# Maxima of the coefficients two with a chunk, split one row group sooner, column transform ahead of the scales, last pyramid's levels interleaved

## The chip, the cores and the metric

The kernel runs on one core of one Trainium2 chip. The metric is the device time of one execution in microseconds (us), and the number that counts is the median of several runs. Engines are called as the profile calls them: PE (TensorE, matmuls), DVE (VectorE), ACT (ScalarE), POOL (GpSimd) and SP (the queue that issues most DMAs). Each engine takes its instructions in the order in which they were written; between engines only semaphores set an order.

## The reference, cut to what matters

Four layers, each with a residual, on x of shape (4, 32, 256, 256) in float32. `_gn` is a group norm over 16 groups of two channels.

```python
x = x + _L0_conv_ref(_gn(x), L0_conv_weight, L0_conv_bias)   # 3x3 convolution, 32 to 32 channels
x = x + _L1_conv_ref(_gn(x), L1_conv_coeff_real, L1_conv_coeff_imag, L1_conv_proj)  # 32x32 Fourier modes mixed over channels
x = x + _L2_conv_ref(_gn(x))   # 17x17 box mean
x = x + _L3_conv_ref(_gn(x))   # 3 levels of a wavelet pyramid, in the top left corner
```

## The kernel before

**First stage, image by image** (b = 0 to 3, up to about 550 us in the profile). An image lies in SBUF as 128 row pairs by 32 channels. The convolution runs over 16 chunks q of 16 columns: `scale(b, q)` (L909, DVE) applies the first norm to a chunk of the padded input and clears its border, ACT writes its fp16 high part (L640), POOL the rest as a low part (L827), PE adds 96 matmuls (L388 to L390), and `drain(q)` (L971, DVE) adds the result to the image. DVE's iteration q is `scale` of chunk q + 2, `drain(q)`, eight `bn_stats` of an eighth of the image (L977) and, with image 3, the maxima below. PE's chunk q waits for chunk q - 2 to be drained and for its own low part. Then PE transforms the image's rows in 16 groups n (L417), each copied to SBUF by ACT (L666, semaphore `a_ready`; from group 3 on PE waits for the copy of group n - 3), and 8 groups `ig` of columns (L443), which ACT and DVE split into two fp16 parts `XM` (L687, `modes_low`, L1028). In between DVE works out the second norm (`stats(1, b)`, L873 to L902).

**Coefficients.** With image 3, eight DMAs bring the mixing coefficients into the place of an older image, as 16 blocks m of 128 by 1024. They have to be scaled by their largest magnitude and split into two fp16 parts before the mix: `coef_max(m)` (L955, DVE) takes one block's maximum; L995 joins the 16 (`bound_ready` 1); PE turns the column of 128 maxima into a row (L432, after row group 0), DVE reduces it (L999, `bound_ready` 2), PE spreads it to all partitions (L435, after row group 1), DVE makes the factors (L1003 to L1010, `bound_ready` 3). Then ACT's `split_high(m)` (L648) and DVE's `split_low(m)` (L960) go through the blocks; `split_high(m)` waits for `split_low(m - 2)`, whose place it writes. The high parts of blocks 0 and 1 are kept elsewhere and copied at the end (L1052). `expand` (L1061, DVE; L840, POOL) lays out XM for the mix, and PE's 8 mix blocks `jg` follow (L485 to L487), the first when two halves of expand and all splits are done.

**Statistics' chain.** From the mixed modes DVE works out the third norm in closed form, in a row of dependent small instructions (L1118 to L1147) that end in the semaphore `scales_ready`. PE's `cols(0)` (L517, a column transform back) waits for it, then ACT's `columns_out(0)` (L731) applies the scales, PE's `cols(1)` and `spec(0)` (L526) follow, and DVE's `spec_add(0)` (L1162) adds the first channel.

**Third stage** (from about 617 us). Steps n = 0 to `STEPS`: in each, every engine does its part for one channel (spectrum added, two box sums, squares), and beside it the pyramid of the previous image, in groups m of four channels, 8 an image, a group every four steps. A part of a group with lag L stands in step 41 + 4m + L (`group_at`). The last image's groups m = 24 to 31 have no channel left beside them. The parts of a group, with their lags: DVE `columns_start` 0 (L1217), `columns_end` 1 (L1223, L1226, semaphore `uw_ready`), `right` 2 (L1235), `odd_rows` 6 (L1242), `pyramid_add` 11 (L1249); PE `rows1` 3 and 4 (L562), `low2` 6 and `low3` 7 (L569 to L571); ACT `first_out` 5 (L762), `second_out` 7 (L771, L772, L774), `third_out` 8 (L780, L781), `left` 4 and 6 (L788). They chain: `rows1` needs `columns_end`; `first_out` needs `rows1`; `odd_rows` and `low2` need `first_out`; `second_out` needs `low2`, and its third instruction (L774) `odd_rows`; `low3` needs `second_out`; `third_out` needs `low3`; `pyramid_add` needs `third_out` and both `left`. After m = 24, odd groups have buffers of their own. SP stores a group (1 MB) when `pyramid_add` is done.

## Time and profile before

| | us |
|---|---|
| median of 3 runs | 1135.93 |
| all runs | 1136.70, 1134.86, 1135.93 |
| the profiled execution | 1134.86 |
| its span in the profile | 1133.1 |
| busy: PE, DVE, ACT, POOL | 1016.2, 950.9, 620.4, 317.0 |

The profile is of the fastest of the three runs; 1.8 us of its time lie around the span. Busy times are means over stages with different limits, so the reading goes by stage: the coefficients of image 3 (from 446 to 555 us), the statistics' chain (606 to 619 us) and the last pyramid (1070 to 1133 us) are the three places that the change touches.

### The profile page before, as it was taken

Reading aid. Unit: us, or ns where it says so; the run is one execution under the profiler, and the core shown is the slowest. Engines: PE = TensorE matmul, PEld = TensorE weight load, DVE = VectorE, ACT = ScalarE, POOL = GpSimd, SP = SyncE. Lnnn points to the kernel's source line nnn. Section 1 sums busy time; section 2 is a strip of 40 time slices with the busy share of each in tenths; the row PEclk is TensorE's granted clock in tenths of the full one; section 3 lists DMA queues with packets and bytes.
Section 4 is the critical chain, followed back from the end, with each engine's and each line's share of the span. In section 5 each row is a group of like instructions: output and inputs, shape, how many; then the busy total and the mean of one; then the engine's idle time right before and its main releaser. Section 6 shows DMA issues by size and latency. Waiting matters only on the chain.

```text
span 1133.1 us, 28049 instructions
## 1 busy us (share of the span) xinstructions
PE 1016.2 (90%) x11330; PEld 919.6 (81%) x11330; DVE 950.9 (84%) x2130; ACT 620.4 (55%) x1271; POOL 317.0 (28%) x212
## 2 busy tenths in 40 slices
PE   0699999999999999999796999899989999899665
PEld 0699999999899999999785888687768877777443
DVE  7488868878688858997796788899999999999985
ACT  5333362325523362215463777677777777787664
POOL 0244014430344014430230444323323232233000
PEclk9999999999999999998897999999999999999999
DMA  9665088614874099500007000003444333441244
GB/s 385 254 240 175 1 326 325 232 48 185 347 257 144 1 364 342 183 0 1 1 2 297 1 1 2 1 10 104 149 150 131 138 128 129 146 150 75 112 186 185
DMA packets 27452, 167.40 MB, mean 148 GB/s; under 512 B 3168, under 2 KB 3296, under 8 KB 11872
## 3 DMA queue, kind: packets, MB, share of 16 engines
q1 hardware_dynamic: 23904, 141.04, 34.2%
q10 hardware_dynamic: 3456, 25.17, 5.4%
q8 instruction: 54, 0.88, 0.3%
q14 instruction: 38, 0.31, 0.1%
HBM read 107.47 MB, written 58.72 MB: 147 GB/s over the span
## 4 chain that ended last, share of the span: by engine, by line
PE 52%; DVE 36%; ACT 6%; issue 4%; DMA 1%; POOL 1%; SPq 0%; DVEq 0%; ACTq 0%
PE ps L388 9%; PE ps L389 9%; PE ps L390 9%; PE ps L417 6%; DVE conv_mem L1166 4%; DVE x L1171 4%; PE ps L526 4%; DVE x L1162 4%; PE ps L538 4%; DVE work L1217 3%; DVE work L1223 3%; DVE x L1249 3%; DVE x L1235 2%; PE ps L551 2%; DVE bst L863 2%
## 5 line engine op out<-in xcount | busy, mean ns | idle before, releaser
L388 PE MATMUL ps<-Whi,conv_mem 128*128 128x128 f16 x2048 | 344.7, 219 | 9.0 <-DVE conv_mem L949 6.6
L389 PE MATMUL ps<-Wlo,conv_mem 128*128 128x128 f16 x2048 | 344.6, 219 | 0.0
L390 PE MATMUL ps<-Whi,conv_mem 128*128 128x128 f16 x2048 | 344.6, 219 | 0.0
L847 POOL TENSOR_TENSOR conv_mem<-x,conv_mem 128x512 f16<-128x512 f32 x128 | 148.5, 1160 | 311.9 <-ACT conv_mem L738 311.9
L388 PEld LDWEIGHTS ps<-Whi,conv_mem 128*128 128x128 f16 x2048 | 201.0, 98 | 9.6 <-DVE conv_mem L949 6.8
L389 PEld LDWEIGHTS ps<-Wlo,conv_mem 128*128 128x128 f16 x2048 | 201.0, 98 | 0.0
L390 PEld LDWEIGHTS ps<-Whi,conv_mem 128*128 128x128 f16 x2048 | 201.0, 98 | 0.0
L827 POOL TENSOR_TENSOR conv_mem<-conv_mem 128x1161 f16<-128x1161 f32 x31 | 71.9, 2320 | 235.7 <-ACT conv_mem L640 197.2
L526 PE MATMUL ps<-cst,work 128*128 128x256 f32 x512 | 137.0, 391 | 0.0
L538 PE MATMUL ps<-boxm,conv_mem 128*128 128x256 f16 x1024 | 133.6, 274 | 0.0
L971 DVE SCALAR_TENSOR_TENSOR x<-ps,small,x 128x1024 f32<-128x1024 f32 x64 | 82.1, 1283 | 53.8 <-PE ps L390 53.6
L538 PEld LDWEIGHTS ps<-boxm,conv_mem 128*128 128x128 f16 x1024 | 100.6, 98 | 27.6 <-issue 0.3
L738 ACT ACTIVATE conv_mem<-x 128x512 f16<-128x512 f32 x128 | 80.3, 627 | 76.3 <-DVE x L1162 76.3
L417 PE MATMUL ps<-cst,x 128*128 128x128 f32 x1024 | 120.8, 279 | 0.0
L417 PEld LDWEIGHTS ps<-cst,x 128*128 128x128 f32 x1024 | 117.6, 194 | 0.4 <-issue 0.4
L827 POOL TENSOR_TENSOR conv_mem<-work,conv_mem 128x1161 f16<-128x1161 f32 x32 | 75.6, 2362 | 115.9 <-ACT conv_mem L640 115.9
L1166 DVE TENSOR_TENSOR conv_mem<-ps,conv_mem 128x512 f16<-128x512 f32 x128 | 87.4, 683 | 21.1 <-ACT conv_mem L745 21.0
L977 DVE BATCH_NORM_STATS2 bst<-x 128x6 f32<-128x128 f32 x512 | 104.3, 277 | 0.0
L526 PEld LDWEIGHTS ps<-cst,work 128*128 128x128 f32 x512 | 94.0, 193 | 11.4
L1162 DVE SCALAR_TENSOR_TENSOR x<-x,bst,ps 128x512 f32<-128x512 f32 x128 | 94.6, 739 | 8.6 <-PE ps L526 8.0
L640 ACT ACTIVATE conv_mem<-work 128x1161 f16<-128x1161 f32 x32 | 37.6, 1174 | 117.0 <-PE ps L390 97.9
L551 PEld LDWEIGHTS ps<-boxm,conv_mem 128*128 128x128 f16 x1024 | 68.5, 98 | 39.6 <-issue 29.4
(213 smaller groups left out, 1905.5 us busy)
## 6 DMA issues: line engine op xcount, KB each, us to landing
x<-x_pairs SPq DMA_DIRECT2D x32, 1024.0 KB, 6.4
out<-x SPq DMA_DIRECT2D x32, 1024.0 KB, 4.9
x_dram<-x ACTq DMA_DIRECT2D x24, 1024.0 KB, 7.7
x<-x_dram SPq DMA_DIRECT2D x24, 1024.0 KB, 6.4
conv_mem<-x_blocks SPq DMA_DIRECT2D x32, 580.5 KB, 3.8
work<-x_blocks SPq DMA_DIRECT2D x32, 580.5 KB, 3.9
x<-coeff SPq DMA_DIRECT2D x8, 1024.0 KB, 8.3
cst<-const SPq DMA_DIRECT2D x1, 1282.0 KB, 22.0
```

The lines of the kernel that those rows point to most:

```text
L388: mm(o, xh, Whi[:, d, :], start=d == 0, stop=False)
L389: mm(o, xh, Wlo[:, d, :], start=False, stop=False)
L390: last = mm(o, xl, Whi[:, d, :], start=False, stop=d == 3)
L417: last = mm(ps[:, 4 + n % 3, 128 * cc:128 * cc + 128], X[h][:, 4 * c4 + cc, r, 128 * wh:128 * wh + 128], fh[:, r, :], start=r == 0, stop=r ...
L526: last = mm(ps[:, n % 2, 256 * r:256 * r + 256], U[n // 2 % 4][:, 128 * r:128 * r + 128], c("g")[:, W * (n % 2):W * (n % 2) + W], start=Tr ...
L538: last = mm(ps[:, 2 + n % 2, 256 * wh:256 * wh + 256], x[n % 4][:, r, 128 * wh:128 * wh + 128], bv[:, r, :], start=r == 0 and x is xhi, st ...
L551: last = mm(ps[:, 4, 256 * r + lo_:256 * r + hi_], t[n % 4][:, wh, 128 * r:128 * r + 128], bw[:, wh, lo_:hi_], start=wh == 0 and t is thi, ...
L827: gp.tensor_tensor(flat[0], flat[1], flat[2], ALU.subtract).then_inc(S["lo_ready"], 1)
L847: gp.tensor_tensor(xlo[n % 4].rearrange("p r w -> p (r w)"), X[1 - n // C % 2][:, n % C, :, :].rearrange("p r w -> p (r w)"), xhi[n % 4].r ...
L977: last = v.bn_stats(bst1[:, g, eighth, :], pair.rearrange("p c r w -> p (c r) w"))
L1162: v.scalar_tensor_tensor(image(n), image(n), factor(0, n), ps[:, n % 2, :], ALU.mult, ALU.add).then_inc(S["spec_added"], 1)
L1166: v.tensor_tensor(tlo[n % 4].rearrange("p h s -> p (h s)"), ps[:, 2 + n % 2, :], thi[n % 4].rearrange("p h s -> p (h s)"), ALU.subtract).t ...
```

## The change

Four edits. First, DVE takes two maxima with each of the chunks 9 to 13 of image 3, one with chunk 14 and none with chunk 15, so that block 15's maximum and L995 stand ahead of `drain(15)`. Second, ACT splits block n - 2 after row group n (before: n - 3), and the tail is arranged anew: `split_low(13)` right after `fix_dc`, 14 and 15 among the first mode groups, the two copies after mode group 4. Third, PE's `cols(0)` no longer waits for `scales_ready` but only for what reads its PSUM bank; `scales_ready` is given after scales 0 and 1, and scales 2, 4 and 3 come behind it. Fourth, `group_at` has a lag of its own for the last image's groups.

```diff
+        def group_at(step, lag, last_lag):
+
+            for at, first, end in ((lag, 0, 8 * (B - 1)), (last_lag, 8 * (B - 1), 8 * B)):
+                m = step - at - 41
+                if m >= 0 and m % 4 == 0 and first <= m // 4 < end:
+                    return m // 4
+            return None
...
-            pe.wait_ge(S["scales_ready"], 1)
+            pe.wait_ge(S["px_read"], 8)
...
             cols(0)
+
+            pe.wait_ge(S["scales_ready"], 1)
             cols(1)
...
-                m = group_at(n, 7)
+                m = group_at(n, 7, 9)
                 if m is not None:
                     low3(m)
...
-                    if not more and n >= 3:
-                        split_high(n - 3)
+                    if not more and n >= 2:
+                        split_high(n - 2)
...
-                    if not more and ig % 2 and ig < 6:
-                        split_high(13 + ig // 2)
+                    if not more and ig in (1, 3):
+                        split_high(14 + ig // 2)
...
-                for lag, stage in ((5, first_out), (7, second_out), (8, third_out)):
-                    m = group_at(n, lag)
+                for lag, last_lag, stage in ((5, 5, first_out), (7, 8, second_out), (8, 10, third_out)):
+                    m = group_at(n, lag, last_lag)
...
-                    m = group_at(n, 4 + 2 * half)
+                    m = group_at(n, 4 + 2 * half, 6 + half)
                     if m is not None:
                         left(m, half)
...
                     if not more and q >= 4:
-                        coef_max(q - 4)
-                        if 12 <= q < 15:
-                            coef_max(q)
-                if not more:
-                    link(coef_max(15))
-                    v.tensor_reduce(small[:, 20:21], small[:, 32:48], AX.X, ALU.max).then_inc(S["bound_ready"], 1)
+                        for m in (((0,), (1,), (2,), (3,), (4,), (5, 6), (7, 8), (9, 10), (11, 12), (13, 14), (15,), ()))[q - 4]:
+                            last = coef_max(m)
+                    if not more and q == 14:
+                        link(last)
+                        v.tensor_reduce(small[:, 20:21], small[:, 32:48], AX.X, ALU.max).then_inc(S["bound_ready"], 1)
...
                     fix_dc()
+                    split_low(13)
                     for ig in range(8):
                         modes_low(ig)
-                        if ig in (2, 4, 6):
-                            split_low(12 + ig // 2)
-
-                    dve.wait_ge(S["split_low"], 16)
-                    for m in range(2):
-                        v.tensor_copy(w_high(m), early_high[m]).then_inc(S["split_low"], 1)
+                        if ig in (1, 3):
+                            split_low(14 + ig // 2)
+                        elif ig == 4:
+
+                            dve.wait_ge(S["split_low"], 16)
+                            for m in range(2):
+                                v.tensor_copy(w_high(m), early_high[m]).then_inc(S["split_low"], 1)
...
             v.tensor_scalar(scales[:, 0], tmp2[:, 2], XB, None, ALU.mult)
+            link(v.scalar_tensor_tensor(tmp2[:, 3], scales[:, 5], -1.0, tmp2[:, 2], ALU.mult, ALU.mult))
+            v.tensor_scalar(scales[:, 1], tmp2[:, 3], c("first"), None, ALU.mult).then_inc(S["scales_ready"], 1)
+            dve.wait_ge(S["scales_ready"], 1)
+
             v.tensor_scalar(scales[:, 2], tmp2[:, 2], 1.0 / (BOX * BOX), None, ALU.mult)
-            link(v.scalar_tensor_tensor(tmp2[:, 3], scales[:, 5], -1.0, tmp2[:, 2], ALU.mult, ALU.mult))
-            v.tensor_scalar(scales[:, 1], tmp2[:, 3], c("first"), None, ALU.mult)
-            link(v.reciprocal(scales[:, 4], scales[:, 0]))
+            v.reciprocal(scales[:, 4], scales[:, 0])
             link(v.tensor_tensor(tmp2[:, 3], scales[:, 0], scales[:, 0], ALU.mult))
-            v.tensor_scalar(scales[:, 3], tmp2[:, 3], EPS, None, ALU.mult).then_inc(S["scales_ready"], 1)
-            dve.wait_ge(S["scales_ready"], 1)
+            link(v.tensor_scalar(scales[:, 3], tmp2[:, 3], EPS, None, ALU.mult))
...
-                for lag, stage in ((0, columns_start), (1, columns_end), (2, right), (6, odd_rows), (11, pyramid_add)):
-                    m = group_at(n, lag)
+                for lag, last_lag, stage in ((0, 0, columns_start), (1, 1, columns_end), (2, 2, right), (6, 7, odd_rows), (11, 11, pyramid_add)):
+                    m = group_at(n, lag, last_lag)
```

What this does to the order of instructions, at three places (the changed kernel's line numbers are 3 to 7 higher).

DVE at the end of image 3's chunks, before, from the maxima with chunk 13 (`small<-x`; x holds the coefficients there) to the factors; `x<-ps,small,x` is a drain:

```order
L955 TENSOR_REDUCE small<-x 128x1 x2
L971 SCALAR_TENSOR_TENSOR x<-ps,small,x 128x64x16
L977 BN_STATS bst<-x 128x6 x8
L955 TENSOR_REDUCE small<-x 128x1 x2
L971 SCALAR_TENSOR_TENSOR x<-ps,small,x 128x64x16
L977 BN_STATS bst<-x 128x6 x8
L955 TENSOR_REDUCE small<-x 128x1 x2
L995 TENSOR_REDUCE small<-small 128x1
L977 BN_STATS bst<-x 128x6 x8
L999 TENSOR_REDUCE small<-ps 1x1
L977 BN_STATS bst<-x 128x6 x8
L1003 TENSOR_SCALAR small<-ps 128x1
```

The same stretch of DVE in the changed kernel, from the maxima with chunk 13:

```order
L960 TENSOR_REDUCE small<-x 128x1 x2
L976 SCALAR_TENSOR_TENSOR x<-ps,small,x 128x64x16
L982 BN_STATS bst<-x 128x6 x8
L960 TENSOR_REDUCE small<-x 128x1
L1000 TENSOR_REDUCE small<-small 128x1
L976 SCALAR_TENSOR_TENSOR x<-ps,small,x 128x64x16
L982 BN_STATS bst<-x 128x6 x16
L1004 TENSOR_REDUCE small<-ps 1x1
L982 BN_STATS bst<-x 128x6 x8
L1008 TENSOR_SCALAR small<-ps 128x1
```

Four maxima have gone from here to the chunks 9, 10 and 11, and L995 (now L1000) stands ahead of the last drain and not behind it.

DVE from the low splits (`x<-x,small`) over the mode groups' low parts (`work<-ps,pcol,work`) to the first expand (`conv_mem<-work`), before:

```order
L960 SCALAR_TENSOR_TENSOR x<-x,small 128x1024 x10
L1024 TENSOR_SCALAR ps<-ps,pcol 32x2
L1028 SCALAR_TENSOR_TENSOR work<-ps,pcol,work 128x16x8 x3
L960 SCALAR_TENSOR_TENSOR x<-x,small 128x1024
L1028 SCALAR_TENSOR_TENSOR work<-ps,pcol,work 128x16x8 x2
L960 SCALAR_TENSOR_TENSOR x<-x,small 128x1024
L1028 SCALAR_TENSOR_TENSOR work<-ps,pcol,work 128x16x8 x2
L960 SCALAR_TENSOR_TENSOR x<-x,small 128x1024
L1028 SCALAR_TENSOR_TENSOR work<-ps,pcol,work 128x16x8
L1052 COPY x<-conv_mem 128x1024
L1052 COPY x<-work 128x1024
L1061 COPY conv_mem<-work 32x128x8 x4
```

And changed:

```order
L965 SCALAR_TENSOR_TENSOR x<-x,small 128x1024 x10
L1029 TENSOR_SCALAR ps<-ps,pcol 32x2
L965 SCALAR_TENSOR_TENSOR x<-x,small 128x1024
L1033 SCALAR_TENSOR_TENSOR work<-ps,pcol,work 128x16x8 x2
L965 SCALAR_TENSOR_TENSOR x<-x,small 128x1024
L1033 SCALAR_TENSOR_TENSOR work<-ps,pcol,work 128x16x8 x2
L965 SCALAR_TENSOR_TENSOR x<-x,small 128x1024
L1033 SCALAR_TENSOR_TENSOR work<-ps,pcol,work 128x16x8
L1059 COPY x<-conv_mem 128x1024
L1059 COPY x<-work 128x1024
L1033 SCALAR_TENSOR_TENSOR work<-ps,pcol,work 128x16x8 x3
L1068 COPY conv_mem<-work 32x128x8 x4
```

The last split stands behind four mode groups and not seven, the two copies behind five, and nothing but mode groups is left ahead of expand.

ACT in the last pyramid, before, from `second_out(30)` to `second_out(31)`:

```order
L771 ACTIVATE conv_mem<-ps 128x256
L772 ACTIVATE work<-ps 32x4x64
L774 ACTIVATE work<-ps 32x4x64
L780 ACTIVATE work<-ps 16x4x32
L781 ACTIVATE work<-ps 16x4x32
L788 ACTIVATE x<-x,bst 128x4x128
L762 ACTIVATE work<-ps,bst 128x256 x2
L788 ACTIVATE x<-x,bst 128x4x128
L771 ACTIVATE conv_mem<-ps 128x256
L772 ACTIVATE work<-ps 32x4x64
L774 ACTIVATE work<-ps 32x4x64
```

And changed, the same parts:

```order
L776 ACTIVATE conv_mem<-ps 128x256
L777 ACTIVATE work<-ps 32x4x64
L779 ACTIVATE work<-ps 32x4x64
L767 ACTIVATE work<-ps,bst 128x256 x2
L785 ACTIVATE work<-ps 16x4x32
L786 ACTIVATE work<-ps 16x4x32
L793 ACTIVATE x<-x,bst 128x4x128 x2
L776 ACTIVATE conv_mem<-ps 128x256
L777 ACTIVATE work<-ps 32x4x64
L779 ACTIVATE work<-ps 32x4x64
```

Before, `third_out(30)` (L780, L781) and half of `left(31)` come ahead of `first_out(31)` (L762); changed, `first_out(31)` (L767) comes right behind `second_out(30)`, and both halves of `left(31)` behind `third_out(30)`. On PE `rows1` of a group was cut in two around `low3` of the group before; now all of `rows1` stands ahead of it. DVE's order in the last pyramid is the same in both kernels.

## Rows read from the trace of the kernel before

**Rows 1.** Timeline, DVE, image 3's chunks: start, length, instruction [idle, releaser].

```profile
473.34 1.28 DVE L971 SCALAR_TENSOR_TENSOR x<-ps,small,x 128x1024 f32<-128x1024 f32 x1 [0.37 <-PE ps L390]
...
476.09 1.20 DVE L955 TENSOR_REDUCE small<-x 128x1 f32<-128x1024 f32 x1
...
489.42 1.28 DVE L971 SCALAR_TENSOR_TENSOR x<-ps,small,x 128x1024 f32<-128x1024 f32 x1 [0.36 <-PE ps L390]
...
496.02 1.28 DVE L971 SCALAR_TENSOR_TENSOR x<-ps,small,x 128x1024 f32<-128x1024 f32 x1
...
501.03 1.27 DVE L971 SCALAR_TENSOR_TENSOR x<-ps,small,x 128x1024 f32<-128x1024 f32 x1
...
516.26 0.16 DVE L1003 TENSOR_SCALAR small<-ps 128x1 f32<-128x1 f32 x1 [1.70 <-PE ps L435]
```

**Rows 2.** Timeline, POOL, low part of image 3's chunk 14.

```profile
490.73 2.40 POOL L827 TENSOR_TENSOR conv_mem<-work,conv_mem 128x1161 f16<-128x1161 f32 x1 [3.12 <-ACT conv_mem L640]
```

**Rows 3.** Timeline, PE, image 3's row groups 0 to 3 and the bound.

```profile
505.30 2.00 PE L417 MATMUL ps<-cst,x 128*128 128x128 f32 x16
...
511.34 0.59 PE L432 MATMUL ps<-cst,small 128*1 128x128 f32 x2 [4.04 <-DVE small L995]
...
511.86 3.78 PE L417 MATMUL ps<-cst,x 128*128 128x128 f32 x16
...
516.08 3.88 PE L417 MATMUL ps<-cst,x 128*128 128x128 f32 x32
```

**Rows 4.** Timeline, three engines, from the coefficients' split to the first mix block.

```profile
530.34 1.15 ACT L648 ACTIVATE x<-x,small 128x1024 f16<-128x1024 f32 x1 [0.33 <-DVE x L960]
...
531.79 1.11 ACT L648 ACTIVATE x<-x,small 128x1024 f16<-128x1024 f32 x1
...
543.44 1.28 DVE L960 SCALAR_TENSOR_TENSOR x<-x,small 128x1024 f16<-128x1024 f32 x1 [0.50 <-ACT x L648]
...
546.90 0.35 DVE L1028 SCALAR_TENSOR_TENSOR work<-ps,pcol,work 128x128 f16<-128x128 f32 x1 [0.94 <-ACT work L687]
...
552.83 4.67 DVE L1061 COPY conv_mem<-work 32x1024 f16<-32x1024 f16 x4
...
555.29 0.27 PE L485 MATMUL ps<-conv_mem,x 128*128 128x128 f16 x1 [5.12 <-DVE conv_mem L1061]
...
560.37 2.00 PE L496 MATMUL ps<-conv_mem,boxm 128*128 128x256 f16 x8
```

**Rows 5.** Stretches: us, busy of PE, PEld, DVE, ACT, POOL; PE clock, DMA, GB/s.

```profile
557.00:559.00 2.00, 2.00 (x22) 2.00 (x20) 0.57 (x2) 0.00 (x0) 0.22 (x1) 0.50 0.03 8
...
1082.00:1100.00 18.00, 12.40 (x60) 9.10 (x59) 16.05 (x26) 11.71 (x27) 0.00 (x0) 1.00 0.43 175
```

**Rows 6.** Timeline, three engines, end of the statistics' chain.

```profile
612.56 0.25 DVE L1144 TENSOR_SCALAR bst<-bst,cst 128x64 f32<-128x64 f32 x1
...
613.91 1.19 PE L517 MATMUL ps<-cst,work 128*128 128x256 f32 x2 [6.34 <-DVE bst L1147]
...
615.21 0.56 ACT L731 ACTIVATE work<-ps,bst 128x256 f32<-128x256 f32 x1 [4.80 <-PE ps L517]
```

**Rows 7.** Timeline, DVE, the last image's pyramid.

```profile
1082.79 1.21 DVE L1217 SCALAR_TENSOR_TENSOR work<-x 128x1024 f32<-128x1024 f32 x1
...
1088.07 1.21 DVE L1217 SCALAR_TENSOR_TENSOR conv_mem<-x 128x1024 f32<-128x1024 f32 x1
...
1098.51 0.42 DVE L1242 COPY work<-work 64x512 f32<-64x512 f32 x1 [0.89 <-ACT work L762]
...
1104.64 0.42 DVE L1242 COPY work<-work 64x512 f32<-64x512 f32 x1 [0.89 <-ACT work L762]
...
1123.04 0.42 DVE L1242 COPY work<-work 64x512 f32<-64x512 f32 x1 [4.39 <-ACT work L762]
...
1127.42 1.29 DVE L1249 TENSOR_TENSOR x<-x,work 64x512 f32<-64x512 f32 x2 [2.64 <-ACT work L781]
```

**Rows 8.** Page, part 6, stores: issues, KB each, median us to landing.

```profile
out<-x SPq DMA_DIRECT2D x32, 1024.0 KB, 4.9
```

More of the change, by code:

```diff
@@ L272, in build @@
         STEPS = 41 + 4 * 8 * B + 11
-        def group_at(step, lag):
-            m = step - lag - 41
-            return m // 4 if m >= 0 and m % 4 == 0 and m // 4 < 8 * B else None
+        def group_at(step, lag, last_lag):
[4 more added lines that the diff above has]
+            return None
         def image_of_stats(step, at):
@@ L594, in _ @@
                 for half in range(2):
-                    m = group_at(n, 3 + half)
+                    m = group_at(n, 3 + half, 3 + half)
                     if m is not None:
                         rows1(m, half)
-                m = group_at(n, 6)
+                m = group_at(n, 6, 6)
                 if m is not None:
```

## The prediction

> **What bounds the kernel now.** I read first the chain of waits, then the timelines of the three places that the diff touches, engine by engine, and the granted clock over them. In the chunks of image 3 PE sets the pace: DVE waits 0.36 us for it in every chunk [rows 1]. At their end that turns round: PE stands still for 4.04 us until the 16 maxima are joined, and comes back at half its clock, since row group 1 takes 3.78 where two groups together then take 3.88 [rows 3]. Up to the first mix block the end is set by DVE's queue: PE waits 5.12 for its expand [rows 4]. In the statistics' chain PE starts its column transform only when the last scale is there, and ACT waits for that [rows 6]. In the last pyramid DVE waits 0.89 in a group for ACT's `first_out`, and at its end 4.39 and 2.64 [rows 7]. What lies between these places doesn't change; each us won at one of them is a us of the end, unless the next engine takes its place. That is what the parts below look at.
>
> **Maxima.** A chunk takes PE (489.42 - 473.34) / 3 = 5.36, and DVE 5.00 of own work with one maximum [rows 1]. Drain and `bn_stats` are 476.09 - 473.34 = 2.75; with two maxima they are 501.03 - 496.02 = 5.01, so a maximum is 1.13. With two, a chunk costs DVE 6.13, and 6.60 where chunk 15's borders are cleared (496.02 - 489.42) [rows 1]. So DVE falls behind by 0.77 a chunk from chunk 9 on. Its own work from 473.34: three chunks of 6.13 and one of 6.60 put `drain(13)` at 498.3; 5.0 more, `drain(14)` at 503.3; 2.75 and one maximum and the joining, 0.2, put `bound_ready` 1 at 507.4. It was 511.3 before [rows 3]. The lag reaches PE: a chunk's low part lands 490.73 + 2.40 - 489.42 = 3.7 behind the drain two chunks before it [rows 1, 2]. Chunk 14's lands at 491.7 + 3.7 = 495.4 where PE is free at 494.8, and chunk 15's at 498.3 + 3.7 = 502.0 where PE is free at 500.8. PE thus loses 0.7 and 1.2 and ends the chunks at 507.4 (505.3 before). Then group 0, 2.0 [rows 3]; the bound is there, 0.5; group 1 at the full clock, 1.9; it ends at 511.8. DVE meanwhile has `drain(15)` and two sets of `bn_stats`, 2.75 + 1.5, and L999, 0.3, to 511.9; PE's L435 takes 0.5, and group 2 starts at about 512.5. Before, it was 516.08 [rows 3]. **3.5 won**: 5.9 of standing and half clock go, 2 come back as stalls of the chunks, and the rest is what DVE still has to do.
>
> **Splits.** From group 2 on all is as before until `split_high(5)`, which now stands one row group sooner, but waits for `split_low(3)` in either kernel (idle 0.33 [rows 4]), so it starts at the same distance from group 2. New is that the copy of row group 8 stands behind it and no longer ahead. `split_high(5)` starts 530.34 - 516.08 = 14.3 behind the start of group 2 [rows 3, 4], and with 1.45 for it and the copy (531.79 - 530.34) the copy ends at about 15.8. PE needs it for group 11, which starts nine groups of 1.85 behind group 2, at 16.6. Behind that ACT goes on at 1.45 a group against PE's 1.85, and has caught up by group 15. So PE isn't stopped, by a margin of some 0.8. At the end of the groups ACT is a block further on than before: block 12's low split (543.44 [rows 4]) comes 1.1 sooner, one row group of 1.85 less the 0.75 that the split gets ready behind PE's pace. From there to expand it was 9.4 [rows 4], in which DVE waited 0.94 for ACT's mode groups; these now find DVE at work on a split. The two copies still stand ahead of expand, only elsewhere: they win nothing by themselves. Together **2.0**. Ends for both parts: 3.5, if the new late copies eat what the splits win, and 6.5, if further small waits of ACT and DVE go too. I take 5.5, the sum, as its terms are rows of the same instructions.
>
> **The clock at the first mix block.** It ran at 1.2 of 2.4 GHz (granted clock 0.50 [rows 5]): 560.37 - 555.29 = 5.1 [rows 4], where 2.5 would do. PE's idle time ahead of it shrinks from 5.12 to about 3.2, for behind the fifth mode group's low part, which PE's last mode group waits for, DVE has only two copies, three small parts and its half of expand. Whether the clock falls in 3.2 no row shows: it had fallen behind the 4.04 of rows 3, and did not fall in the last pyramid, whose PE is idle for 5.6 of 18 us in short pieces (clock 1.00 [rows 5]). Ends -0.5 (it falls, and comes back later) and 2.4; I take **1.0**, nearer to the fall, as 3.2 is nearer to 4.04.
>
> The Trainium skill, TensorE: Matmul & The Clock Gate, section What's actually happening, says that "the default state is throttled, and activity releases the throttle", so that a block after a pause begins slow whenever the pause was long enough. By that alone this term would be 0 and the sum 1.0 less.
>
> **Statistics' chain.** `columns_out(0)` started at 615.21, behind L1147, `cols(0)` and its 1.19 [rows 6]. Now it needs L1144, which without L1142 (0.1) ahead of it ends at 612.7 [rows 6]; `cols(0)` is then long done, since it waits only for what DVE and ACT read before L1119's sums. 615.21 - 612.75 = **2.4**. The four instructions that moved behind, about 1.1, lie under `cols(1)` and `spec(0)`, which DVE awaits for over 3 us; without that cover they'd cost 1.1. Ends 1.9 and 3.0, as PE runs at half clock here and may get the full one a little sooner or later.
>
> **Last pyramid.** Where DVE doesn't wait, a group takes 1088.07 - 1082.79 = 5.28; with the wait 1104.64 - 1098.51 = 6.13 [rows 7]. ACT's old ring of `first_out`, `second_out`, `third_out`, `left` with PE's two levels in it is that 6.13. Now `first_out(m + 1)` follows `second_out(m)` at once, and the two levels of neighbouring groups overlap; In 18 us, 2.9 groups of 6.13, ACT is busy for 11.7 and PE for 12.4 [rows 5], so about 4.0 and 4.2 a group, both under 5.28. DVE's order is unchanged, so DVE paces. Its waits up to `odd_rows(30)`, one of 0.72 and four of 0.89, go: 4.3. Behind that, `odd_rows(31)` follows 2.0 after `odd_rows(30)` (L774, then `first_out(31)`) and not 6.13, which is another 4.1; and from `odd_rows(31)` to the last add it is 4.4 + 0.3 (1127.42 - 1123.04 [rows 7], plus a half of `left(31)` that now stands in between). **8.0**. The stores come closer together, but one lands 4.9 behind its issue [rows 8], less than a group, and the last one is issued some 4 behind the one before, so that it may be late by up to 1. Ends 6.0 and 8.5.
>
> **Sum.** 5.5 + 1.0 + 2.4 + 8.0 = 16.9. The profiled execution is 1134.86 (span 1133.1), so 1118.0; it lies 1.07 under the median of the runs, and against that the time is **1119.0**. With all low ends it is 10.9 won or 1125.0, with all high ends 20.4 or 1115.5.
>
> **Rivals.** *A ring of its own in the pyramid.* `third_out(m)` and both `left` now stand behind `first_out(m + 1)`, which needs DVE's `columns_end(m + 1)`; `second_out` stands behind both `left`. If ACT so comes late for DVE's `odd_rows` again, the 4.3 stay lost: 1123.3. Against it, ACT would have 1.2 to spare in each group. 8%.
>
> *The stalls cost clock.* If the 0.7 and 1.2 ahead of chunks 14 and 15 make the clock fall, chunk 15 takes 5.4 more, and the first row groups up to 3.7: 1124 to 1128. For it speaks that row group 1 ran at half clock behind 4.04 of idleness [rows 3]; against it that the last pyramid's PE, with 5.6 of 18 us idle in short pieces, was granted the full clock [rows 5]. 6%. The Trainium skill's page named above asks, in its section Why this matters for your kernels, to leave no long pauses between bursts of matmuls; it speaks for this rival only if these pauses count as long.
>
> *The change does not do what it says.* The levels of neighbouring groups do not overlap, for PE's `low2(m + 1)` stands behind `low3(m)` and so behind `second_out(m)`, and ACT's ring keeps its 6.13; the stalls of the chunks give back all of the 3.5. Left are the scales: 1133.5. Against it, `second_out(m)` is now done before `first_out(m + 1)` starts. 3%.
>
> *Slower.* ACT's copies of the row groups stand behind splits that wait for DVE, and PE's group n waits for the copy of group n - 3. The margin is 0.8. Beyond it PE is stopped in each of groups 11 to 15; if it loses its clock there too, these groups cost 1.9 more each, 9.5, the mode groups behind them at half clock 6, and the stops some 1.3 each, 6.5: 22 together, which is 1141. It decides against the change only from 16.9 on, that is if the clock goes for groups and modes both. 3%.
>
> **Chances.** The forecast 80%, the pyramid's ring 8%, the clock 6%, not doing what it says 3%, slower 3%. The range takes the bounds of the sum and reaches to the pyramid's rival and into the clock's: 1115.0 to 1125.0. About 0.2% (2.3 us) is what a measurement of this kernel can tell from no change. Faster by more 94%, within it 3%, slower 3%: only the fourth and the fifth case are not faster.
>
> **What would show it.** PE's wait ahead of L432 near zero, and group 1 as short as its neighbours; pauses of PE of about 0.7 and 1.2 ahead of the last two chunks; group 2 some 3.5 sooner; ACT's copy of row group 8 late, but no PE pause at group 11; expand about 5.5 and spec about 9 sooner than before; a period of 5.28 in the last pyramid with no wait ahead of `odd_rows` but for the last group. A period near 6.13, or half clock in row groups 0 to 15, would prove it wrong.

## The result, and the profile after

| | before | after |
|---|---|---|
| median of 3 runs, us | 1135.93 | 1120.18 |
| all runs, us | 1136.70, 1134.86, 1135.93 | 1120.53, 1119.54, 1120.18 |
| the profiled execution, us | 1134.86 | 1120.53 |
| its span, us | 1133.1 | 1118.7 |

The ratio is 0.9855, with a 95% interval of 0.9841 to 0.9869: 15.75 us faster by the medians, where 16.9 had been forecast. The profiled executions differ by 14.3, since the one of before is the fastest of its three and the one of after the slowest. Already `drain(9)` of image 3, ahead of every changed instruction, comes 0.73 later in the profile of after (474.07 against 473.34 in [rows 1]); so the times below are compared as distances between two instructions of one profile.

**Chunks of image 3.** Timeline of DVE in the kernel after: start, length, instruction [idle before, releaser].

```profile
474.07 1.28 DVE L976 SCALAR_TENSOR_TENSOR x<-ps,small,x 128x1024 f32<-128x1024 f32 x1 [0.37 <-PE ps L394]
...
492.53 1.28 DVE L976 SCALAR_TENSOR_TENSOR x<-ps,small,x 128x1024 f32<-128x1024 f32 x1
...
499.14 1.28 DVE L976 SCALAR_TENSOR_TENSOR x<-ps,small,x 128x1024 f32<-128x1024 f32 x1
...
508.12 0.17 DVE L1000 TENSOR_REDUCE small<-small 128x1 f32<-128x16 f32 x1
508.34 1.29 DVE L976 SCALAR_TENSOR_TENSOR x<-ps,small,x 128x1024 f32<-128x1024 f32 x1
...
512.64 0.26 DVE L1004 TENSOR_REDUCE small<-ps 1x1 f32<-1x128 f32 x1
```

A chunk with two maxima takes DVE (492.53 - 474.07) / 3 = 6.15, the one with chunk 15's border 6.61, and DVE no longer waits for PE. (Chunks 13 to 15 have three maxima where they had six, so three have gone to the chunks 9 to 11, not four.) PE pays for that in windows of the same kernel (length, busy PE, PEld, DVE, ACT, POOL, clock, DMA share, GB/s); the next rows are those of the first mix block and of the last pyramid.

```profile
495.50:501.00 5.50, 4.73 (x85) 4.69 (x85) 5.22 (x12) 1.17 (x1) 1.28 (x2) 1.00 0.01 1
501.00:507.00 6.00, 5.07 (x92) 4.90 (x90) 6.00 (x18) 0.00 (x0) 1.64 (x1) 1.00 0.00 0
490.00:520.00 30.00, 27.79 (x387) 26.89 (x385) 27.79 (x83) 7.25 (x9) 8.15 (x3) 1.00 0.00 1
551.00:552.00 1.00, 1.00 (x20) 1.00 (x19) 1.00 (x1) 0.00 (x0) 0.96 (x2) 0.99 0.00 0
552.00:555.00 3.00, 3.00 (x32) 3.00 (x30) 0.15 (x2) 0.00 (x0) 0.98 (x1) 0.50 0.02 5
1082.00:1100.00 18.00, 15.84 (x75) 11.97 (x74) 17.57 (x27) 14.70 (x35) 0.00 (x0) 1.00 0.52 213
```

PE stands still for 0.77 ahead of chunk 14 and for 0.93 ahead of chunk 15, and the granted clock stays at 1.00 from 490 to 520. On PE's timeline the bound is now there when it is asked for:

```profile
508.14 2.00 PE L421 MATMUL ps<-cst,x 128*128 128x128 f32 x16
510.08 0.38 PE L436 MATMUL ps<-cst,small 128*1 128x128 f32 x2
510.38 2.05 PE L421 MATMUL ps<-cst,x 128*128 128x128 f32 x16
512.95 0.38 PE L439 MATMUL ps<-small,cst 1*128 1x1 f32 x2 [0.52 <-DVE small L1004]
513.26 3.84 PE L421 MATMUL ps<-cst,x 128*128 128x128 f32 x32
...
520.88 18.11 PE L421 MATMUL ps<-cst,x 128*128 128x128 f32 x160
```

Where [rows 3] had 4.04 of idleness and a row group of 3.78, there is now no wait ahead of L436, one of 0.52 for DVE's L1004 ahead of L439, and a group of 2.05. Group 2 starts 39.19 behind `drain(9)` (513.26 - 474.07), before 42.74. The 160 matmuls from 520.88 on are row groups 6 to 15 without a pause.

**Splits and first mix block.** ACT's `split_high(5)` and copy of row group 8, DVE's first expand, PE's first mix block:

```profile
527.63 1.15 ACT L653 ACTIVATE x<-x,small 128x1024 f16<-128x1024 f32 x1 [2.29 <-DVE x L965]
528.69 0.60 ACT L671 ACTIVATE work<-ps 128x256 f32<-128x256 f32 x1
...
548.14 3.95 DVE L1068 COPY conv_mem<-work 32x1024 f16<-32x1024 f16 x4
...
550.89 0.22 PE L489 MATMUL ps<-conv_mem,x 128*128 128x128 f16 x1 [3.57 <-POOL conv_mem L845]
...
554.99 2.00 PE L500 MATMUL ps<-conv_mem,boxm 128*128 128x256 f16 x8
```

Expand comes 74.07 behind `drain(9)`, before 79.49 (552.83 in [rows 4]). PE's pause ahead of the mix is 3.57, before 5.12, and it now ends with POOL's half of expand, not DVE's. The block begins at the full clock (0.99) and loses it only at about 552 (windows above): it takes 4.10, before 5.08.

**Statistics' chain.** DVE's last of the two scales that are waited for, and ACT's first column output:

```profile
607.10 0.26 DVE L1150 TENSOR_SCALAR bst<-bst,cst 128x64 f32<-128x64 f32 x1
...
607.39 0.56 ACT L736 ACTIVATE work<-ps,bst 128x256 f32<-128x256 f32 x1 [2.35 <-DVE bst L1150]
```

In [rows 6] PE's L517 and its 1.19 stood between the scales and ACT. Now ACT starts as the scale ends.

**Last pyramid.** DVE:

```profile
1087.04 1.21 DVE L1225 SCALAR_TENSOR_TENSOR work<-x 128x1024 f32<-128x1024 f32 x1
...
1102.87 1.21 DVE L1225 SCALAR_TENSOR_TENSOR conv_mem<-x 128x1024 f32<-128x1024 f32 x1
...
1108.56 0.42 DVE L1250 COPY work<-work 64x512 f32<-64x512 f32 x1 [0.33 <-ACT work L767]
1109.01 1.29 DVE L1257 TENSOR_TENSOR x<-x,work 64x512 f32<-64x512 f32 x2
1113.10 1.28 DVE L1257 TENSOR_TENSOR x<-x,work 64x512 f32<-64x512 f32 x2 [2.80 <-ACT work L786]
```

The period is (1102.87 - 1087.04) / 3 = 5.28, DVE is busy for 17.57 of 18 us (16.05 in [rows 5]), and the waits of 0.89 are gone. `odd_rows(31)` waits 0.33 where [rows 7] had 4.39.

### The profile page after: what moved, and what is told of

Its sections match the earlier page's. It is cut to its first block, busy times and chain, and to the rows that moved or that the text cites. A ratio compares the mean times of both kernels' runs of the same rounds, so it can differ in the third digit from the quotient of the medians.

```text
span 1118.7 us, 28050 instructions
## 1 busy us (share of the span) xinstructions
PE 1017.4 (91%) x11330; PEld 920.7 (82%) x11330; DVE 950.6 (85%) x2130; ACT 618.9 (55%) x1271; POOL 316.7 (28%) x212
## 4 chain that ended last, share of the span: by engine, by line
PE 50%; DVE 39%; ACT 4%; issue 4%; POOL 1%; DMA 1%; SPq 0%; DVEq 0%; ACTq 0%; POOLq 0%
PE ps L392 9%; PE ps L393 9%; PE ps L394 9%; PE ps L421 6%; DVE conv_mem L1174 5%; PE ps L529 4%; DVE x L1179 4%; DVE x L1170 4%; PE ps L541 4%; DVE x L1257 4%; DVE work L1225 4%; DVE work L1231 3%; DVE x L1243 3%; DVE bst L982 2%; PE ps L554 2%
## 5 line engine op out<-in xcount | busy, mean ns | idle before, releaser
L554 PE MATMUL ps<-boxm,conv_mem 128*128 128x136 f16 x1024 | 81.8, 223 | 20.2 <-DVE x L1179 19.7
```

Of the source, the lines that this page charges most:

```text
L554: last = mm(ps[:, 4, 256 * r + lo_:256 * r + hi_], t[n % 4][:, wh, 128 * r:128 * r + 128], bw[:, wh, lo_:hi_], start=wh == 0 and t is thi, ...
```

## The experiments

Each kernel was timed beside the kernel before, in 5 to 11 runs (the kernel after in 3); ratios are to that, with 95% intervals. "By the medians" compares the medians of the table. The table takes five distances from each profile's timelines: **A** from `drain(9)` to DVE's first expand, **B** from that expand to ACT's first read of mix block 0, **C** from that read to `columns_out(0)`, **D** the third stage's second image (`columns_start(8)` to `columns_start(16)`), **E** from `columns_start(24)` to the last add.

| kernel | A | B | C | D | E | median, us | ratio, interval |
|---|---|---|---|---|---|---|---|
| before | 79.49 | 7.78 | 54.60 | 122.75 | 57.15 | 1135.93 | |
| e1_pyramid | 80.10 | 7.78 | 54.61 | 122.87 | 49.15 | 1128.25 | 0.9927 (0.9914 to 0.9941) |
| e2_maxima | 75.90 | 6.71 | 55.01 | 122.65 | 58.35 | 1132.65 | 0.9972 (0.9962 to 0.9982) |
| e3_chain | 80.19 | 7.78 | 52.14 | 122.69 | 57.16 | 1134.46 | 0.9987 (0.9978 to 0.9996) |
| e4_splits | 78.11 | 7.25 | 54.62 | 124.28 | 58.34 | 1134.86 | 0.9988 (0.9979 to 0.9997) |
| g1_act_order | 80.19 | 6.58 | 55.14 | 122.67 | 57.19 | 1133.83 | 0.9979 (0.9970 to 0.9988) |
| g2_pe_order | 80.15 | 7.78 | 54.60 | 122.89 | 62.87 | 1142.32 | 1.0050 (1.0036 to 1.0063) |
| after | 74.07 | 7.10 | 52.15 | 124.20 | 49.32 | 1120.18 | 0.9855 (0.9841 to 0.9869) |
| f1_right_pool | 74.08 | 7.96 | 52.17 | 124.10 | 48.96 | 1118.69 | 0.9842 (0.9826 to 0.9857) |
| f2_keep_clock | 74.07 | 5.63 | 52.16 | 124.08 | 49.34 | 1116.90 | 0.9828 (0.9814 to 0.9841) |
| h1_keep_more | 74.08 | 5.63 | 52.17 | 122.72 | 49.16 | 1115.12 | 0.9815 (0.9802 to 0.9828) |
| h2_fewer_maxima | 71.96 | 6.92 | 52.64 | 122.84 | 49.16 | 1116.19 | 0.9830 (0.9816 to 0.9844) |
| h3_half_right | 74.07 | 7.25 | 52.17 | 122.68 | 48.84 | 1118.45 | 0.9851 (0.9835 to 0.9867) |
| h4_all | 74.07 | 5.63 | 52.18 | 122.67 | 46.69 | 1112.39 | 0.9794 (0.9780 to 0.9809) |

**The four parts one by one.** The theory was that each pays at its own place and that they add up.

```diff
-                m = group_at(n, 7)
+                m = group_at(n, 7, 9)
...
-                for lag, stage in ((5, first_out), (7, second_out), (8, third_out)):
+                for lag, last_lag, stage in ((5, 5, first_out), (7, 8, second_out), (8, 10, third_out)):
...
-                    m = group_at(n, 4 + 2 * half)
+                    m = group_at(n, 4 + 2 * half, 6 + half)
```

> The kernel before with the lags of the last image's pyramid alone. Theory (the four parts are priced one by one and add up): 7.8 us faster, all of it behind the first group of the last pyramid, whose period falls from 6.13 to 5.28 us. Rival 1 (the ring between VectorE and ScalarE closes another way when the tail is reached from the old start): about 4 us, the period at 5.7. Rival 2 (some of the 7.8 belongs to the run and not to the lags): under 7 us.

E falls by 8.0, and B, C and D stay; the kernel is 7.7 us faster. The period is 5.28, so the ring was no property of the later start.

```diff
-                        coef_max(q - 4)
-                        if 12 <= q < 15:
-                            coef_max(q)
...
+                        for m in (((0,), (1,), (2,), (3,), (4,), (5, 6), (7, 8), (9, 10), (11, 12), (13, 14), (15,), ()))[q - 4]:
+                            last = coef_max(m)
+                    if not more and q == 14:
...
```

> The kernel before with the maxima two with a chunk alone. Theory: row group 2's copy comes 3.6 us sooner, and the kernel is 3.6 us faster, as TensorE's pauses of 0.8 and 0.9 us ahead of the last two chunks cost nothing more than themselves. Rival 1 (what is won ahead of group 2 is lost again in the row groups, since the splits still stand one group later): 1.5 to 2.5 us. Rival 2 (the pauses cost the clock): under 1 us.

A falls by 3.6 against the profile of before and by 4.2 against the four others whose code is unchanged there (80.10 to 80.19). Group 2 itself starts 39.19 behind `drain(9)`, 42.75 in those four as in the kernel before; the 0.6 by which these two differ lies behind it. The kernel is 3.3 us faster; E, in which nothing was changed, was 1.2 longer in this profile, which the part on the clock explains. By A rivals 1 and 2 fall.

```diff
-            pe.wait_ge(S["scales_ready"], 1)
+            pe.wait_ge(S["px_read"], 8)
...
             cols(0)
+
+            pe.wait_ge(S["scales_ready"], 1)
             cols(1)
...
+            v.tensor_scalar(scales[:, 1], tmp2[:, 3], c("first"), None, ALU.mult).then_inc(S["scales_ready"], 1)
...
```

> The kernel before with the two scales ahead of the other three and the first column transform ahead of the wait for them alone. Theory: 2.4 us faster, the first column output of the third stage 2.4 us sooner, the half clock around it unmoved. Rival 1 (the two scales alone do it, the column transform was hidden): 1.2 us. Rival 2 (the matmul ahead of the scales shifts the stretch at half clock onto the third stage's start): under 1 us.

C falls by 2.46, as the theory has it. The time, 1.5 us faster, has an interval of 0.5 to 2.5 us that reaches just to it; the size rests on the profile.

```diff
-                    if not more and n >= 3:
-                        split_high(n - 3)
+                    if not more and n >= 2:
+                        split_high(n - 2)
...
+                    split_low(13)
...
```

> The kernel before with the splits a row group sooner, and the end of the splits among the mode groups, alone. Theory: the expansion ahead of the mix starts about 2 us sooner and the first mix block 2 us, so 2.0 us faster, or up to 3 us where the shorter pause ahead of the mix shortens the half clock too. Rival 1 (VectorE was not late with the splits, the copies of the row groups are now later by one split each and TensorE waits for them): 0 to 1 us slower. Rival 2 (without the earlier group 2 the splits have no earlier bound to start from and win nothing): within 0.5 us of the kernel before.

A falls by 1.4 (2.0 against the other unchanged ones): the splits win without an earlier bound, and by A both rivals fall. The kernel is 1.1 us faster (0.3 to 2.4, which by itself would leave the second rival standing), while D and E, unchanged, were 1.5 and 1.2 longer in this profile. In A, e2 and e4 together give 3.6 + 1.4 = 5.0, the kernel after 5.4. The four ratios add up to 0.0126 below one (each by about 0.0009 to 0.0014 uncertain), the kernel after lies 0.0145 below: they add up within the intervals.

**Which half of the pyramid's edit does it?** ScalarE's lags without TensorE's, and TensorE's without ScalarE's; both edits are shown against the kernel after.

```diff
-                m = group_at(n, 7, 9)
+                m = group_at(n, 7, 7)
```

> The kernel before with ScalarE's and VectorE's new lags in the last image's pyramid, TensorE's order as it was. Theory (neither half of the edit wins alone): low3 of a group still stands ahead of the second half of the next group's rows1, and ScalarE's first_out of that group now stands behind second_out, so the two form a ring of second_out 1.1, low3 1.2, rows1's half 1.2, first_out 1.0, low2 1.2 or third_out with left 2.1: a period of 6 to 6.6 and 0 to 3 us slower than before. Rival (ScalarE's order alone is what held the ring): period 5.3, 7.7 us faster.

```diff
-                for lag, last_lag, stage in ((5, 5, first_out), (7, 8, second_out), (8, 10, third_out)):
+                for lag, last_lag, stage in ((5, 5, first_out), (7, 7, second_out), (8, 8, third_out)):
...
-                    m = group_at(n, 4 + 2 * half, 6 + half)
+                    m = group_at(n, 4 + 2 * half, 4 + 2 * half)
```

> The kernel before with TensorE's new lag of low3 in the last image's pyramid, ScalarE's and VectorE's as they were. Theory: ScalarE's third_out of a group still stands ahead of the next group's first_out and waits for low3, so the ring of second_out, low3, third_out, left, first_out and low2 stays at 5.8 to 6.2: within 2 us of the kernel before. Rival (TensorE's order alone is what held the ring): period 5.3, 7.7 us faster.

Neither wins the 7.7, so both rivals fall; the sizes of the theory were off in both, and for ScalarE's order the direction too. With it alone a group takes 5.87 (6.13 before), and the kernel is 2.7 us faster than the median of 1136.55 of the kernel before beside it, where 0 to 3 slower was expected. E shows nothing of that, but this profile has half clock at the start of the last pyramid, as those of e2_maxima and e4_splits have; against their 58.35 it is 1.2 shorter. With TensorE's order alone a group takes 6.42 and the kernel is 5.8 us slower, by the same median, where 2 at most was expected. PE, and then ACT, in that kernel:

```profile
1096.72 0.72 PE L573 MATMUL ps<-work,cst 128*128 128x256 f32 x2 [2.39 <-ACT work L766]
```

```profile
1094.37 0.27 ACT L784 ACTIVATE work<-ps 16x128 f32<-16x128 f32 x1 [1.55 <-PE ps L575]
1094.65 0.27 ACT L785 ACTIVATE work<-ps 16x128 f32<-16x128 f32 x1
1094.82 0.80 ACT L792 ACTIVATE x<-x,bst 128x512 f32<-128x512 f32 x1
1095.65 1.02 ACT L766 ACTIVATE work<-ps,bst 128x256 f32<-128x256 f32 x2
```

`third_out` waits 1.55 for `low3`, which now comes later; behind it stand `left` and `first_out` of the next group, for which PE's `low2` waits 2.39. Each engine's new order takes the other's for granted.

**Is it VectorE's own work that delays the end of the chunks?** One maximum a chunk, over 11 of the 16 blocks.

```diff
+            v.memset(small[:, 32:48], 0.0)
...
-                        for m in (((0,), (1,), (2,), (3,), (4,), (5, 6), (7, 8), (9, 10), (11, 12), (13, 14), (15,), ()))[q - 4]:
+                        for m in (((0,), (1,), (2,), (3,), (4,), (5,), (7,), (9,), (11,), (13,), (15,), ()))[q - 4]:
```

> The kernel after without the second maximum in each of the chunks 9 to 13: the bound is taken over 11 of the 16 blocks. Theory (VectorE's own work of 6.15 a chunk is what delays the end of the chunks, and TensorE's pauses of 0.8 and 0.9 us come from it): the chunks keep TensorE's 5.36, the last drain comes 2.0 us sooner after that of chunk 9, and row group 2 and the whole kernel 2.0 us sooner than after. Rival 1 (the five maxima fit into VectorE's slack, and the pauses have another cause): no change. Rival 2 (once VectorE is free, TensorE's row groups 0 and 1 and the two steps of the bound set the time of group 2): 0.5 to 1 us.

A falls by 2.1 below the kernel after, as forecast. By the medians it is 4.0 us faster than after; the 1.4 by which D was longer in the profile of after may be part of that.

**The clock.** Matmuls that nothing reads, in the pause ahead of the first mix block and in two of the statistics' chain.

```diff
                 if jg == 0:
+                    pe.wait_ge(S["box_in"], 16)
+                    for _ in range(28):
+                        mm(ps[:, 7, 0:256], pick[:, 0, :], boxm[:, 0:256], start=True, stop=True)
                     pe.wait_ge(S["split_low"], 18)
...
+            for _ in range(18):
+                mm(ps[:, 1, 0:256], pick[:, 0, :], boxm[:, 0:256], start=True, stop=True)
             pe.wait_ge(S["groups_ready"], 1)
...
             cols(0)
+            for _ in range(44):
+                mm(ps[:, 7, 0:256], pick[:, 0, :], boxm[:, 0:256], start=True, stop=True)
```

> The kernel after, with matmuls whose results nothing reads in TensorE's pauses ahead of the first mix block (28) and in the statistics' chain (18 and 44). Theory (the half clock of both places comes from the pause ahead of it): the first mix block runs at the full clock and ends 1.7 us sooner, the first spectra and box sums of the third stage too, up to 2 us; 2 to 3.7 us faster than the kernel after, near 1117. Rival 1 (the half clock comes at these places whatever stands there): same time. Rival 2 (the extra matmuls end late and keep TensorE from its work): slower by up to 1 us.

Windows of this kernel, in the columns above:

```profile
552.00:555.00 3.00, 3.00 (x34) 2.11 (x32) 1.60 (x6) 1.60 (x6) 0.61 (x1) 1.00 0.00 0
604.00:613.00 9.00, 7.59 (x49) 6.11 (x48) 5.11 (x15) 3.96 (x7) 2.31 (x3) 1.00 1.01 425
```

In the kernel after the same windows have a clock of 0.50. B falls by 1.47, and from `columns_out(0)` to `spec_add(0)` it is 2.36 (607.91 - 605.55) where the kernel after has 3.73. By the medians it is 3.3 us faster than after, and the intervals only touch; both rivals fall. The Trainium skill, TensorE: Matmul & The Clock Gate, section What's actually happening, says that activity releases the throttle; these two windows, at 1.00 with the pauses filled, agree.

```diff
+                if image_of_stats(n, 10) is not None and n < C * B + 3:
+                    pe.wait_ge(S["tlo_ready"], n - 2)
+                    for _ in range(28):
+                        mm(ps[:, 2 + (n - 1) % 2, 0:256], pick[:, 0, :], boxm[:, 0:256], start=True, stop=True)
                 if 3 <= n < C * B + 3:
                     box2(n - 3)
```

The last run's matmuls are in this kernel too.

> The kernel after with the unread matmuls of the run before, and 28 more in TensorE's pause of 3.3 to 3.5 us at the start of images 2, 3 and 4 of the third stage, where VectorE works out the norm. Theory (the half clock behind each of these pauses is what makes an image's time differ from run to run, 120.7 or 121.9 for the first, 122.7 or 124.2 for the second): the first three images take no more than the shorter of these, the chip gives the full clock throughout, and the time is 2 to 5 us under that of the run before, near 1113. Rival 1 (VectorE paces these stretches, so TensorE's clock there costs nothing): within 1 us of the run before. Rival 2 (the extra matmuls keep TensorE from box2): 1 to 3 us slower than the run before.

The clock is 1.00 behind these pauses too: first the kernel after, then this one, each from 5.3 behind `columns_start(8)` (us, busy PE, clock, DMA share, GB/s).

```profile
838.00:844.00 6.00, 4.45 (x17) 0.56 0.12 52
```

```profile
833.00:839.00 6.00, 5.71 (x47) 1.00 0.16 64
```

D is 122.72 and the first image 119.69 (120.68 in the kernel after). By the medians it is 1.8 us under the run before, by the ratios 1.5; the intervals overlap, so theory and rival 1 aren't told apart by the time.

The profiles together tell them apart, as far as D goes. At the start of the second image PE stands still for about 3.3 in every kernel whose pause is not filled. Behind that the clock is at half for 7 us in the four profiles with a D of 124.08 to 124.28, and for 3.5 at most in the ten with 122.65 to 122.89. Two of them, the kernel after and h2_fewer_maxima:

```profile
836.00:848.00 12.00, 8.66 (x43) 0.72 0.23 94
834.00:846.00 12.00, 8.66 (x53) 0.86 0.27 104
```

A long stretch at half clock thus goes with 1.4 us more, as the theory has it, and a short one with nothing, as rival 1 has it. E differs in the same way. The clock over 12 us from about 2 behind `columns_start(24)` on, in the kernel before, e2_maxima, g1_act_order and the kernel after:

```profile
1072.00:1084.00 12.00, 7.82 (x38) 1.00 0.28 115
1069.00:1081.00 12.00, 9.11 (x31) 0.72 0.27 110
1073.00:1085.00 12.00, 9.44 (x30) 0.72 0.27 111
1066.00:1078.00 12.00, 9.45 (x32) 0.72 0.26 109
```

In the old order E is 57.15 at the full clock and 58.35 behind the half clock; in the new order it is 49.15 (e1_pyramid, whose clock there is 1.00) and 49.32 (after). So the new order also takes in nearly all of what the half clock costs here.

**What paces the last pyramid now?** Its right halves taken from DVE, all to GpSimd or half of them to ScalarE.

```diff
+            pool.wait_ge(S["norm_ready"], B)
+            for m in range(8 * (B - 1), 8 * B):
+                k, g = m // 8, m % 8
+                pool.wait_ge(S["uw_ready"], m + 1)
+                for gi in range(2 * g, 2 * g + 2):
+                    xo = X[1 - k % 2][:, 2 * gi:2 * gi + 2, :, 128:W].rearrange("p c r w -> p (c r) w")
+                    last = gp.tensor_scalar(xo, xo, norms[k % 2][:, 2, gi:gi + 1], norms[k % 2][:, 3, gi:gi + 1], ALU.mult, ALU.add)
+                last.then_inc(S["right_added"], 1)
...
+                if m >= 8 * (B - 1):
+                    return
```

> The kernel after, with the last image's right halves scaled by GpSimd instead of VectorE. Theory (VectorE's own work of 5.28 a group paces the last pyramid): 1.0 goes from each group of VectorE's, and ScalarE paces next with about 4.5 a group; about 5 us faster than the kernel after, near 1115. Rival 1 (GpSimd's two instructions take over 2.2 us each and are late for the stores, or slow VectorE down where both run): same time or up to 5 us slower. Rival 2 (the stores set the end, not VectorE): under 1 us.

1.0 of work went from DVE's group and the period fell by 0.2, to 5.09 (1092.70 to 1102.87 in two). DVE, then POOL:

```profile
1081.10 0.56 DVE L1261 COPY work<-work 64x512 f32<-64x512 f32 x1 [1.34 <-issue]
...
1087.62 1.21 DVE L1234 SCALAR_TENSOR_TENSOR work<-x 128x1024 f32<-128x1024 f32 x1
1088.86 1.59 DVE L1240 TENSOR_TENSOR work<-work,x 128x1016 f32<-128x1016 f32 x1
...
1091.03 1.75 DVE L1268 TENSOR_TENSOR x<-x,work 64x512 f32<-64x512 f32 x2
```

```profile
1079.85 1.52 POOL L861 TENSOR_SCALAR x<-x,bst 128x512 f32<-128x512 f32 x2 [4.16 <-DVE work L1243]
1085.54 3.85 POOL L861 TENSOR_SCALAR x<-x,bst 128x512 f32<-128x512 f32 x2 [4.16 <-DVE conv_mem L1243]
```

POOL's pair takes 1.52 where DVE stands still and 3.85 where it works; DVE's addition in `columns_end` takes 1.59 beside it and 1.22 without, the two of `pyramid_add` 1.75 and 1.28: 0.8 together, which is what the period lacks. In the group where POOL's pair takes 1.52, DVE's copy starts 1.34 late instead. That is rival 1. The time is not told apart from the kernel after.

```diff
+            def right_half(m):
+                k, gi = m // 8, 2 * (m % 8) + 1
...
+                act.activation(xo, xo, ident, bias=norms[k % 2][:, 3, gi:gi + 1], scale=norms[k % 2][:, 2, gi:gi + 1])
...
+                m = group_at(n, 4, 4)
+                if m is not None and m >= 8 * (B - 1):
+                    right_half(m)
...
-                for gi in range(2 * g, 2 * g + 2):
+                for gi in range(2 * g, 2 * g + (1 if m >= 8 * (B - 1) else 2)):
```

> The kernel after with one of the two right halves of every group of the last image scaled by ScalarE, ahead of the group's first_out, instead of by VectorE. Theory (VectorE's own work paces the last pyramid, and ScalarE has 0.6 to spare in each group): a group takes 4.8 instead of 5.28, 3.3 us faster than after. Rival 1 (first_out comes later by ScalarE's 0.8 and VectorE waits for it again): 5.3 to 5.5 a group, the same time or 1 us slower. Rival 2 (the stores set the end): under 1 us.

DVE's `columns_start` in this kernel:

```profile
1085.26 1.21 DVE L1235 SCALAR_TENSOR_TENSOR work<-x 128x1024 f32<-128x1024 f32 x1
...
1090.08 1.21 DVE L1235 SCALAR_TENSOR_TENSOR conv_mem<-x 128x1024 f32<-128x1024 f32 x1
```

A group takes 4.82, as the theory says. Yet E is only 0.5 shorter than in the kernel after, and two things go with that. The groups 25 and 26 still take 5.57 and 5.89, in a stretch whose clock is lower than in any of the four above (the same 12 us):

```profile
1064.00:1076.00 12.00, 9.45 (x27) 0.57 0.29 121
```

And from the last `columns_start` to the last add it is now 11.29 (1111.01 - 1099.72), 10.23 in the kernel after; ScalarE's extra instruction of group 31 now stands ahead of the last `first_out`. The time is not told apart from the kernel after. So the last kernel leaves group 31 to DVE and takes in all the unread matmuls; against h3_half_right:

```diff
-                if m is not None and m >= 8 * (B - 1):
+                if m is not None and 8 * (B - 1) <= m < 8 * B - 1:
...
```

> The kernel after with all the unread matmuls of the two runs on the clock, and one of the two right halves of the last image's groups but the very last scaled by ScalarE. Theory: groups of 4.8 from the first of the last pyramid on, as the clock is up there, and the tail behind the last group as short as in the kernel after, since VectorE keeps both halves of group 31: 2.5 to 3 us under the run with all the unread matmuls alone, near 1112.5. Rival (the stores or ScalarE set the tail, as in the run with half of the right halves): 1 us or less under it.

E is 46.69, 2.5 less than in h1_keep_more, and the time 2.7 less by the medians, 2.4 by the ratios; these two intervals overlap a little. The groups 25 and 26 take 4.99 and 4.82, at a clock of 0.86 in these 12 us. From the last `columns_start` to the last add it is 10.78, so only half of the longer tail is gone; the rest stays open. It is the fastest of all: 0.9794 (0.9780 to 0.9809) of the kernel before, and its interval lies wholly below that of the kernel after.

## Why the prediction was right, and where it was off

- **What bounds the kernel, place by place.** Held. "Each us won at one of them is a us of the end": the four parts, done alone, add up within the intervals.
- **Maxima, 3.5.** Held in size and in its steps: 6.15 and 6.61 a chunk (6.13 and 6.60 forecast), pauses of 0.77 and 0.93 (0.7 and 1.2), group 2 sooner by 42.74 - 39.19 = 3.55 (as in e2_maxima alone). That DVE's maxima are what is left is shown by h2_fewer_maxima, which gives 2.1 more. The rival by which the pauses cost clock falls: 1.00 throughout.
- **Splits, 2.0.** Both parts together 5.42, forecast 5.5, and 6.1 against the four other profiles of unchanged code; the splits alone 1.4 to 2.0. The copy of row group 8 ended 16.0 behind the start of group 2 (15.8 forecast, 16.6 allowed), and PE ran on. One link went otherwise: after the change PE waits for POOL's expand, 3.57, not for DVE's, about 3.2.
- **The clock at the first mix block, 1.0.** This is the step that missed its size. B was 0.68 shorter in the profile of after; but five profiles with the new splits and this pause unfilled have 6.92, 7.10, 7.25, 7.25 and 7.96, a mean of 7.30, and six with the old splits have 7.78 four times, 6.71 and 6.58, a mean of 7.40. So what the shorter pause wins is not told apart from nothing: the clock falls behind 3.57 of idleness too, and for a time that differs from run to run. Only with the pause filled is B 5.63, three times of three. Without the term the sum is 15.9 and the forecast 1120.0; both sums lie in the interval of the measured one, 14.9 to 18.1. The sentence drawn from the Trainium skill, TensorE: Matmul & The Clock Gate, section What's actually happening, by which this term is 0, was the nearer one. The slow start that the prediction drew from it was there in f1_right_pool and h2_fewer_maxima, whose block ran at 0.50 in its first us; in the kernel after it ran at 0.99 and fell then.
- **Statistics' chain, 2.4.** Held: 2.45, and 2.46 alone.
- **Last pyramid, 8.0.** Held: 7.83, and 8.00 alone, with the period of 5.28; at half clock on both sides it is 9.03 (58.35 - 49.32). Its reason was told by halves: ScalarE's order was named as the ring, but ScalarE's order alone leaves 5.87, and TensorE's alone 6.42. Both have to move.
- **What the sum left out.** The profiled execution was to be 1118.0 and was 1120.53. Of the 2.5, 0.73 was there before the first changed instruction, and 1.45 lies in the third stage's second image. Nothing was changed in it: over the fourteen profiles D is 122.65 to 122.89 ten times and 124.08 to 124.28 four times, the latter with e4_splits as well, while h3_half_right holds all of the change and has 122.68. It goes with the longer half clock behind PE's pause there, 0.56 for 6 us in the kernel after, for which the sum had no term. In its median the kernel after was 1.2 from the forecast.

## What to carry over

In a ring that runs through two engines, work out the period of each half of a reordering by itself: one engine's new order can be worth nothing, or cost, until the other's follows. Where two engines are each the bound in turn, a fixed piece of work is best laid where the other one has slack, and its price is what the paced engine then stands still, here 1.7 instead of 4.04 and half a clock. Before pricing a term that hangs on TensorE's clock, look at how it scatters between profiles of the same code, and before reading a difference off two profiles, at the clock on both sides; with the pause filled with unread matmuls, the term was here the same number three times of three.

## What was not expected of the hardware

- GpSimd and VectorE hold each other up when both work on SBUF: 3.85 instead of 1.52 for two of GpSimd's `tensor_scalar`, 1.59 instead of 1.22 for an addition of VectorE. The Trainium skill, SBUF — State Buffer, section SBUF: two separate sides, says that the two share a pair of ports as an exclusive lock, and that the other "fully blocks"; VectorE's copy that started 1.34 late agrees with a lock. The same section of the Trainium skill says that whichever instruction starts first has the pair for its whole length. VectorE's L1234 agrees: it has two inputs in SBUF, ran while GpSimd's pair took 3.85, and itself kept its 1.21.
- A matmul block behind an idle stretch can start at the full clock and lose it while it is busy (0.99, then 0.50 in the windows of the kernel after); behind the same pause of 3.57 it is at 0.50 from its first us in f1_right_pool. So the half clock need not sit where the pause is.
